# Feed-forward stage: separate PSUM banks for gate and up products, four tanh buffers

### Which function is being tuned?

```python
def _quant_act(x):
    scale = jnp.maximum(jnp.max(jnp.abs(x), axis=-1, keepdims=True), EPS) / 127.0
    return jnp.clip(jnp.round(x / scale), -128.0, 127.0) * scale

def bitlinear(x, w):
    return jnp.einsum('bsi,oi->bso', _quant_act(x), _quant_weight(w))

h = _L0_tok_ref(x, ...)
h = h + _L0_attn_ref(_layernorm(h), ...)
x = _layernorm(h)
gate = jax.nn.sigmoid(bitlinear(x, w_gate))      # 512 -> 2048
up = bitlinear(x, w_up)                          # 512 -> 2048
h = h + bitlinear(gate * up, w_down)             # 2048 -> 512
```

### What does the change do?

The gate products keep two PSUM banks, which are now released by the tanh that reads them. The up products get four banks, one for each group, released by the product in `gated` one tile earlier. The tanh writes to four buffers instead of two. The semaphore `gu_ps` is split in `gate_ps` and `up_ps`: the tanh waits for the gate product alone, and `gated` for the tanh and the up product. The order of the instructions on every engine stays as it was.

```diff
--- before.py
+++ after.py
@@ -1147,7 +1147,6 @@
     U = 4
     NI = NT // U
     HF = FF // 2
-    GB, UB = 0, 2
     AM, SX, IX, TG, CH, HM, SH, ISH, IH, DQ = range(10)
     with ExitStack() as ctx:
         sb = lambda n, s, d: ctx.enter_context(nc.sbuf_tensor(n, s, d))
@@ -1161,14 +1160,15 @@
         x16 = sb("f_x16", [P, 2, D], F16)
         xb = sb("f_xb", [P, 2, D], BF16)
         xq = sb("f_xq", [P, U, KD, P], BF16)
-        th = sb("f_th", [P, 2, D], F32)
+        th = sb("f_th", [P, NFF, D], F32)
         hh = sb("f_hh", [P, 2, FF], F32)
         mh = sb("f_mh", [P, NFF], F32)
         h16 = sb("f_h16", [P, 2, HF], F16)
         hs = sb("f_hs", [P, 2, HF], BF16)
         hq = sb("f_hq", [P, 2, KF, P], BF16)
         sc = sb("f_sc", [P, U, 10], F32)
-        psA = ctx.enter_context(nc.psum_tensor("f_psA", [P, 4, 512], F32))
+        psG = ctx.enter_context(nc.psum_tensor("f_psG", [P, 2, 512], F32))
+        psU = ctx.enter_context(nc.psum_tensor("f_psU", [P, NFF, 512], F32))
         psD = ctx.enter_context(nc.psum_tensor("f_psD", [P, 512], F32))
         h_in = [sem(f"f_h_in{u}") for u in range(U)]
         r_in = [sem(f"f_r_in{u}") for u in range(U)]
@@ -1176,7 +1176,7 @@
         xq_in = [sem(f"f_xq_in{u}") for u in range(U)]
         hq_in = [[sem(f"f_hq_in{s}{b}") for b in range(2)] for s in range(2)]
         var_set, root_set = sem("f_var_set"), sem("f_root_set")
-        x16_set, xb_set, gu_ps, th_set, hh_set = (sem(n) for n in ("f_x16_set", "f_xb_set", "f_gu_ps", "f_th_set", "f_hh_set"))
+        x16_set, xb_set, gate_ps, up_ps, th_set, hh_set = (sem(n) for n in ("f_x16_set", "f_xb_set", "f_gate_ps", "f_up_ps", "f_th_set", "f_hh_set"))
         ih_set, h16_set, hs_set, d_ps, o_set = (sem(n) for n in ("f_ih_set", "f_h16_set", "f_hs_set", "f_d_ps", "f_o_set"))
         link_sem, down_in, held = sem("f_link"), sem("f_down_in"), sem("f_held")
         block = ctx.enter_context(nc.Block())
@@ -1208,7 +1208,7 @@
                 sp.wait_ge(xb_set, t + 1)
                 sp.sem_inc(held, 1)
                 if not (isinstance(t, int) and t < U):
-                    sp.wait_ge(gu_ps, NFF * (t - U + 1))
+                    sp.wait_ge(up_ps, NFF * (t - U + 1))
                 sp.sem_inc(held, 1)
                 sp.dma_start_transpose(xq[:, u, :, :], xb[:, u % 2, :]).then_inc(xq_in[u], 16)
 
@@ -1285,9 +1285,10 @@
             def it(t, u, r):
                 for n in range(NFF):
                     if has(t, 0):
-                        act.wait_ge(gu_ps, NFF * t + n + 1)
-                        act.wait_ge(hh_set, NFF * t + n + 1)
-                        act.activation(th[:, n % 2, :], psA[:, GB + n % 2, :], ACT.Tanh,
+                        act.wait_ge(gate_ps, NFF * t + n + 1)
+                        if not (isinstance(t, int) and t == 0):
+                            act.wait_ge(hh_set, NFF * (t - 1) + n + 1)
+                        act.activation(th[:, n, :], psG[:, n % 2, :], ACT.Tanh,
                                        scale=sc[:, u, TG:TG + 1]).then_inc(th_set, 1)
                     if has(t, -1):
                         pu, pr = at(u, r, -1)
@@ -1305,12 +1306,19 @@
             def gate_up(t, u, r, n):
                 if n == 0:
                     pe.wait_ge(xq_in[u], 16 * (r + 1))
-                pe.wait_ge(hh_set, NFF * t + n + 1)
-                for b, w in ((GB, wgq), (UB, wuq)):
-                    for k in range(KD):
-                        m = pe.matmul(psA[:, b + n % 2, :], xq[:, u, k, :], w[:, k, n * D:(n + 1) * D],
-                                      start=(k == 0), stop=(k == KD - 1))
-                m.then_inc(gu_ps, 1)
+                first = isinstance(t, int) and t == 0
+                if not (first and n < 2):
+                    pe.wait_ge(th_set, NFF * t + n + 1 - 2)
+                for k in range(KD):
+                    m = pe.matmul(psG[:, n % 2, :], xq[:, u, k, :], wgq[:, k, n * D:(n + 1) * D],
+                                  start=(k == 0), stop=(k == KD - 1))
+                m.then_inc(gate_ps, 1)
+                if not first:
+                    pe.wait_ge(hh_set, NFF * (t - 1) + n + 1)
+                for k in range(KD):
+                    m = pe.matmul(psU[:, n, :], xq[:, u, k, :], wuq[:, k, n * D:(n + 1) * D],
+                                  start=(k == 0), stop=(k == KD - 1))
+                m.then_inc(up_ps, 1)
 
             def down(t, u, r):
                 s = u % 2
@@ -1356,7 +1364,7 @@
 
             def top(n, t, u):
 
-                dve.wait_ge(hh_set, NFF * t + n + 1 + 2)
+                dve.wait_ge(hh_set, NFF * t + n + 1)
                 return dve.tensor_reduce(mh[:, n:n + 1], hh[:, u % 2, n * D:(n + 1) * D], AX.X, ALU.max,
                                          apply_absolute_value=True)
 
@@ -1364,8 +1372,9 @@
                 if n == 0 and not (isinstance(t, int) and t < 2):
                     dve.wait_ge(h16_set, 2 * (t - 1))
                 dve.wait_ge(th_set, NFF * t + n + 1)
-                dve.scalar_tensor_tensor(hh[:, u % 2, n * D:(n + 1) * D], th[:, n % 2, :], 1.0,
-                                         psA[:, UB + n % 2, :], ALU.add, ALU.mult).then_inc(hh_set, 1)
+                dve.wait_ge(up_ps, NFF * t + n + 1)
+                dve.scalar_tensor_tensor(hh[:, u % 2, n * D:(n + 1) * D], th[:, n, :], 1.0,
+                                         psU[:, n, :], ALU.add, ALU.mult).then_inc(hh_set, 1)
 
             def result(t, u, r):
                 dve.wait_ge(d_ps, t + 1)
@@ -1375,7 +1384,6 @@
                                          ALU.mult, ALU.add).then_inc(o_set, 1)
 
             def start():
-                dve.sem_inc(hh_set, 2)
                 link = Link(dve, link_sem)
                 dve.tensor_scalar(stat[:, 1, :], mvs[:, :, 1], LN_EPS, None, ALU.add).then_inc(var_set, 1)
                 link(dve.tensor_scalar(hsw[:, :], sw[:, :], 0.5, None, ALU.mult))
```

### Where does the old version spend its time?

How to read it: one execution, slowest core, us unless ns; L and a number is a source line. 1 busy time by engine, 2 the same in 40 slices (tenths; PEclk the granted TensorE clock), 3 DMA queues, 4 the chain that set the end, 5 groups by cost and what they waited for, 6 DMA issues and landing times. The chain is left out here.

```text
span 1412.4 us, 26435 instructions
## 1 busy us (share of the span) xinstructions
PE 1283.6 (91%) x8672; PEld 858.5 (61%) x8672; DVE 1060.3 (75%) x2008; ACT 700.7 (50%) x1016; POOL 539.0 (38%) x686
## 2 busy tenths in 40 slices
PE   5999999996788999999999999998649999999997
PEld 4887878885665666777777776665323444444442
DVE  4566575775558788988898888887458888888884
ACT  3523233222316566555555555564426666666664
POOL 6344333311436776666666666773300000000000
PEclk9999999998769999999999999999879999999999
DMA  7647565423494555666666665553044555555553
GB/s 255 223 141 242 121 223 137 148 93 133 97 221 75 102 121 118 119 114 118 130 130 130 109 111 113 117 106 65 34 146 109 134 138 130 134 143 128 127 126 97
DMA packets 187305, 185.64 MB, mean 131 GB/s; under 512 B 98672, under 2 KB 132720, under 8 KB 185712
## 3 DMA queue, kind: packets, MB, share of 16 engines
q1 hardware_dynamic: 176736, 156.87, 47.1%
q0 software_dynamic: 7680, 25.17, 6.7%
q10 hardware_dynamic: 2832, 2.89, 0.9%
HBM read 115.92 MB, written 47.19 MB: 115 GB/s over the span
## 5 line engine op out<-in xcount | busy, mean ns | idle before, releaser
L733 ACT ACTIVATE stage<-a_ps 128x1536 f32<-128x1536 f32 x128 | 185.7, 1451 | 74.7 <-PE a_ps L898 74.7
L643 POOL TENSOR_SCALAR_AFFINE_SELECT stage<-stage 128x512 f32<-128x512 f32 x256 | 159.2, 645 | 59.4 <-ACT stage L733 56.0
L1005 DVE TENSOR_REDUCE a_mx<-a_ps 128x4 f32<-128x1024 f32 x128 | 156.1, 1220 | 5.1 <-PE a_ps L880 5.1
L1311 PE MATMUL f_psA<-wgq,f_xq 128*128 128x512 bf16 x512 | 133.8, 384 | 24.4 <-DMA f_xq<-f_xb 12.6
L1290 ACT ACTIVATE f_th<-f_psA,f_sc 128x512 f32<-128x512 f32 x128 | 87.0, 680 | 93.4 <-PE f_psA L1311 93.2
L1311 PE MATMUL f_psA<-wuq,f_xq 128*128 128x512 bf16 x512 | 133.1, 383 | 0.0
L1367 DVE SCALAR_TENSOR_TENSOR f_hh<-f_th,f_psA 128x512 f32<-128x512 f32 x128 | 87.5, 683 | 54.7 <-ACT f_th L1290 52.8
L1323 PE MATMUL f_psD<-f_wdq,f_hq 128*128 128x512 bf16 x512 | 117.2, 382 | 6.4 <-DMA f_hq<-f_hs 6.3
L1002 DVE TENSOR_REDUCE a_mx<-a_ps 128x4 f32<-128x512 f32 x128 | 87.9, 687 | 35.5 <-PE a_ps L871 35.5
L253 PE MATMUL e_psY<-e_whi,e_xhi 128*128 128x512 f32 x384 | 107.2, 402 | 7.3 <-DVE e_xlo L366 7.3
L285 ACT ACTIVATE e_sq<-e_y 128x512 f32<-128x512 f32 x32 | 20.2, 632 | 185.3 <-DVE e_y L371 185.3
(11 more groups left out here) (160 smaller groups left out, 2864.0 us busy)
## 6 DMA issues: line engine op xcount, KB each, us to landing
a_Q<-pq_scratch SPq DMA_DIRECT2D x192, 128.0 KB, 5.5
e_raw<-in_w_ffn SPq DMA_DIRECT2D x12, 1024.0 KB, 7.8
pq_scratch<-a_parts SPq DMA_DIRECT2D x32, 384.0 KB, 2.6
h_scratch<-e_h SPq DMA_DIRECT2D x32, 256.0 KB, 2.4
hb<-h_scratch SPq DMA_DIRECT2D x16, 512.0 KB, 5.8
stage<-h_scratch SPq DMA_DIRECT2D x16, 512.0 KB, 7.2
h_scratch<-stage SPq DMA_DIRECT2D x16, 512.0 KB, 6.5
f_hb<-h_scratch SPq DMA_DIRECT2D x32, 256.0 KB, 2.8
```

The source lines that it names most:

```text
L643: pool.affine_select(out=v, in_=v, compare_op=ALU.is_ge, fill=0.0, base=0, pattern=[[0, REP], [1, P]], channel_multiplier=-1).then_inc(cau ...
L733: act.activation(PR[:, g % 3, :], bank(TB, 3), ACT.Exp, scale=HD ** -0.5).then_inc(exp_set, 1)
L1005: dve.reduce_max(mx[:, 1, REP * g:REP * (g + 1)], bank(SB + 1, 2).rearrange("p (h k) -> p h k", h=REP), axis=AX.X)\
L1311: m = pe.matmul(psA[:, b + n % 2, :], xq[:, u, k, :], w[:, k, n * D:(n + 1) * D], start=(k == 0), stop=(k == KD - 1))
```

### How fast was the old version?

| quantity | value |
|---|---|
| median of the timed runs | 1414.08 us |
| the profiled execution, its own time | 1414.18 us |
| its span in the profile | 1412.4 us |
| TensorE busy | 1283.6 us (91%) |
| VectorE busy | 1060.3 us (75%) |
| ScalarE busy | 700.7 us (50%) |
| TensorE busy in a 40 us stretch of the steady feed-forward stage (1180 to 1220 us) | 39.07 us, granted clock 1.00 |
| VectorE, ScalarE busy in the same stretch | 33.05 us, 26.04 us |

### Did it help?

The kernel now needs 0.69% less time.

The changed kernel takes 1405.39 us (median of five runs, 1404.94 to 1411.67) where the kernel before, in five runs, took 1416.0 us. The ratio is 0.9931 with a 95% interval of 0.9911 to 0.9951. It is faster by 0.5 to 0.9%.

The account below looks back on a forecast made before the run. The prediction took a VectorE and ScalarE loop of 10.62 us a tile as the bound, with TensorE close at 10.35 us. Gains of 5 + 3 + 1 = 9 us gave 1405.5 us, range 1400.5 to 1411 us.

Parts of the forecast that it names:

- The mechanism: Steady feed-forward tiles: removing waits on top of the VectorE and ScalarE loop cuts the period from 10.81 to 10.62 us.
- two waits: Every second tile: TensorE waiting for the product two groups back, the tanh for up matmuls it doesn't read; both removed.
- The loop as floor: VectorE and ScalarE: scales, hidden rounding, tanh of group 1, product; 10.62 us a tile, untouched by the change.
- the steady term: Steady feed-forward tiles: period falls from 10.81 to 10.62 us, over 26 tiles 5 us.
- TensorE's lead at the end: Last two tiles end earlier by TensorE's lead of 2 to 3 us, last tanh hidden: some 3 us.
- The first tiles: First feed-forward tiles, run at a lower granted clock: gain of at most 1 us.
- The feared loss of clock: TensorE: denser matmuls cost granted clock, 0.93 instead of 1.00, kernel 1422 us; slower by over 0.5% had chance 0.04.

### Why was the prediction right, and where its terms were off?

The prediction was 1405.5 us, and the changed kernel took 1405.39. The mechanism held in the steady stage, but coming within 0.1 us of the time was luck. About 9 us were taken off a median of 1414.08 us, but beside the changed kernel the kernel before took 1416.0 us, so the gain was 10.6 us. In the profile the feed-forward stage gained 10.3 us: the three terms, 5 us for the steady tiles, 3 us for the end and 1 us for the first tiles, were in truth 6.5, 1.4 and 2.5 us.

**The main cause.** The feed-forward stage got 10.3 us shorter, 6.5 us of it because 25 steady tiles went from 10.805 to 10.544 us each. Before, the tanh of group 2 waited until the up matmuls of its group were through, ScalarE did its work late, and in every second tile VectorE stood 0.2 to 0.4 us for the tanh of group 3. Splitting the semaphore alone, with the old banks, brought 10.541 us a tile; the new banks and tanh buffers alone, with the tanh still waiting for the up product, brought 10.540. Each half removes the same lateness in the steady stage, so their gains don't add. The prediction named two waits, TensorE's for the product two groups back and the tanh's for the up matmuls, and didn't say that removing one is enough. With the split alone TensorE's weight loads still waited 11.6 us in 240 us for products, at no cost to the pace.

**The loop as floor: right, but sized wrong.** The prediction took 10.62 us from one group-1 product to the next as the floor, "with nothing else waited for". It was 10.50 us. In the timeline of before the group-3 tanh ended at 1211.53 us and its product began at 1211.57: the tanh came just in time, so no idle time is shown, but VectorE began that product 0.72 us after it began the instruction ahead of it, where in the changed kernel it is 0.60 us. This step is why the steady term was 5 and not 6.5 us. That the loop is indeed the limit was shown by the changed kernel with the tanh of group 1 moved ahead of the hidden rounding: 10.360 us a tile and 1397.94 us in all. The Trainium skill says, in "TensorE: Matmul & The Clock Gate" under "Architectural detail: the array is 16× 32×32, not 1× 128×128", that the queues of ScalarE and VectorE are strictly first in, first out; this case agrees, as moving one instruction ahead in ScalarE's list gave 0.18 us a tile.

**TensorE's lead at the end: right up to the last product.** Predicted were 3 us, as TensorE runs ahead of VectorE and the last tanh (0.7 us of the 3) hides behind the up matmuls. The last gate-times-up product came 2.49 us sooner after the last tile's input maximum (the maximum that VectorE takes over each tile's input). The semaphore split alone made that 0.68 us, which is the tanh off the path, and the new banks and buffers the other 1.81 us, which is the lead; with these alone it was 1.84 us. Behind that product 1.13 us were lost again, in a stretch that the prediction didn't look at: the last 16 down matmuls ran 6.08 us after 5.19 us of idleness, instead of 4.93 us after 5.02, at a mean granted clock of 0.58 instead of 0.73.

**The first tiles: underrated.** At most 1 us was predicted, and 2.46 us came. The prediction saw that the first tiles run at a low clock, but not that the kernel before fell back to it. Rows of TensorE in the kernel before, and its stretch of 1069 to 1075 us (us, busy and count of PE, PEld, DVE, ACT and POOL; then granted clock, DMA share, GB/s):

```profile
1058.97 1.02 PE L1311 MATMUL f_psA<-wgq,f_xq 128*128 128x512 bf16 x4 [2.27 <-DVE f_hh L1367]
...
1068.85 1.87 PE L1311 MATMUL f_psA<-wgq,f_xq 128*128 128x512 bf16 x4 [2.31 <-DVE f_hh L1367]
1070.51 1.87 PE L1311 MATMUL f_psA<-wuq,f_xq 128*128 128x512 bf16 x4
```
```profile
1069.00:1075.00 6.00, 6.00 (x21) 2.34 (x20) 3.59 (x11) 2.92 (x5) 0.00 (x0) 0.73 0.79 147
```

The same of the changed kernel:

```profile
1067.36 1.02 PE L1313 MATMUL f_psG<-wgq,f_xq 128*128 128x512 bf16 x4 [0.75 <-ACT f_th L1291]
...
1070.20 1.04 PE L1313 MATMUL f_psG<-wgq,f_xq 128*128 128x512 bf16 x4 [0.96 <-ACT f_th L1291]
```
```profile
1069.00:1075.00 6.00, 5.04 (x25) 2.21 (x24) 4.56 (x12) 3.90 (x6) 0.00 (x0) 1.00 0.70 165
```

Before, TensorE waited 2.31 us for a product, and the eight matmuls behind it came 0.42 us apart, at a granted clock of 0.50; on TensorE this cost 8 x 0.21 = 1.7 us. After, the waits there were 0.96 us at most, and the clock stayed at 1.00. The split semaphore with the old banks gained 1.04 of the 2.46 us, and still had the wait (2.32 us) and the fall (0.72 in the same stretch). The other 1.42 us came with the new banks and buffers; how much of them is the clock and how much the shorter waits isn't separated. The three other kernels, all with gate banks freed by the tanh, had waits of 1.18 us at most and no fall. Why the clock fell stays open: in the kernel before, a wait of 2.27 us up to 1058.97 us was followed by four matmuls in 0.86 us at a granted clock of 1.00, so the length of the one wait isn't the whole condition, and no run varied it by itself.

**The feared loss of clock: absent.** The slower case was that denser matmuls cost granted clock. It was 1.00 from 1100 to 1340 us before and after, with TensorE busy 234.49 and 238.77 of the 240 us.

### What carries over to other kernels?

Look for the wait that is wider than what the instruction reads: a tanh that reads the gate product and waits for gate and up together is cured by a second semaphore, which costs no bank and no buffer and here gave the whole steady gain. Here the new banks and tanh buffers together cured the same lateness by giving the producer a lead, and two of the four up banks bought nothing in the steady stage, so try such halves apart before paying for both. A chain of waits that runs over one engine without gaps doesn't make that engine the limit: compare its work per tile (10.35 us) with the pace (10.54 us), and if they differ, look for the loop that closes over the others.

### What did the runs show of the hardware?

- Matmuls of 512 columns have two paces in all six traces: 0.2156 us from start to start (3.45 us for 16) at a granted clock of 1.00, and 0.43 us at 0.50 (1.71 us for the four from 1070.51 us on in the kernel before); these are the levels of 2.4 and 1.2 GHz. The Trainium skill's page "TensorE: Matmul & The Clock Gate", section "Part 1: The HAM clock gate (the "warmup" mystery)", gives 215.7 and 426.7 ns for them, and the trace agrees.
- The low clock near the end of the kernel held for different times in four kernels that do the same there. After 5.19, 5.19, 5.25 and 5.27 us of idleness, the 16 matmuls of the last down product took 6.08 us (the changed kernel), 6.26 (semaphore split alone), 5.49 (two up banks) and 5.54 (tanh of group 1 first). The kernel before took 4.93 us after 5.02 us of idleness, and the new banks and buffers alone 5.17 after 4.20; whether the shorter idleness is the reason isn't shown. With a scatter of 0.8 us among like kernels, one profile each, the 1.13 us lost there can't be put down to the change. Of the point where the clock steps up, the Trainium skill's page "TensorE: Matmul & The Clock Gate", section "What's actually happening", says that it varies. The spread of these four agrees.
- A short idle time isn't shown in brackets: a semaphore that is met just in time cost VectorE 0.12 us (0.72 instead of 0.60 us from one start to the next) with no wait on its row.
- TensorE's busy time hides waits of 0.1 to 0.2 us a tile: from 1100 to 1340 us the changed kernel shows 238.77 of 240 us busy, while the 22.8 tiles of 10.544 us in it hold 22.8 x 10.35 = 236 us of work.
